# Dealing a routing computation over 28 channel groups instead of 16, scattering in fours, and converting expert weights four groups earlier

## The chip, the cores and the metric

One core of a Trainium2 chip runs one launch of the program. The metric is the device time of that launch in microseconds (us); lower is better.

## The reference, cut to what matters

Input `x` is 2 x 4096 tokens of 512 channels (8192 tokens). Both halves work on the layer-normed tokens `xn`.

```python
xn = layernorm(x)
# s: a long convolution per channel, from a sum of 16 decaying exponentials
q = 1 - sigmoid(delta) * sigmoid(alpha)
k[d, t] = sum_n p * beta * gamma * scale * q ** t
s = causal_conv(xn, k) + xn * omega
# g: two experts of eight per token, weights 8 x 512 x 512
vals, idx = top_k(xn @ Wg.T + bg, 2)
w = softmax(vals)
g = silu(sum(w * (xn @ We[idx].T + be[idx])))
out = x + s * g
```

## The kernel before, in words

The program is written engine by engine, with semaphores by hand; each engine runs its own list in order. PE is TensorE, DVE VectorE, ACT ScalarE, POOL GpSimd, SP SyncE. There are three stages.

**Stage 1** (to about 122 us) loads `x` in 64 tiles of 128 tokens, normalizes, transposes and computes the gate logits. It is not touched.

**Stage 2** is the convolution, over 64 groups g = 0 to 63 of eight channels each, 16 groups to a quarter q of the channels. For each group PE does `v_turn` (L1177), `within` (L1206: the part inside a block of 128 tokens, by Toeplitz tiles), `states` of the next group (L1191), and `before` (L1216: the part carried over from earlier blocks). It needs, per group:
- the Toeplitz tile, which ACT's queue loads from the scratch tensor `kr` (L216) and whose lower half ACT copies (`low_half`, L604). Up to group `LG0 * 4 - 1` three tiles rotate; after it a fourth, `TT[3]`, joins, whose memory the routing used until then;
- a copy of the group's tokens, `Xg`, by POOL (L427), ACT (L594) or DVE (L805);
- `carry` of DVE: two short scans (L790) and a product (L795) that give `rhs2`, for which `before` waits;
- ACT's `v_out` (L582), `power_copy` (L588) and `s_back` (L609), which writes the group's result `s` back to `XN`.

Groups 0 to `LG0 * 4 - 1` are straight code; the ones after it are a loop of four groups a pass, except for the last four. DVE also carries out the **routing** between carries: a list of parts (`then((...))`), one entry a group, that ends in `slot_ready` (L1003) and in the experts of each block of 128 slots. After `slot_ready` POOL scatters 64 tiles of token records to `slot_table` in DRAM (L431), 8 at a time on one semaphore, each batch waiting for the one before. SP then loads the table (L343).

During stage 2 the eight experts' weights are loaded into `stage` in halves (SP, L324), and split into two f16 parts each: ACT writes the high part (L630, one a group) and DVE the low part (L837). They are written over quarters 0 and 1 of `XN`, so `s` must have been stored to DRAM first (SP, `store_s`, L318, eight stores of 512 KB for a quarter, each waiting for that quarter's `s_back`).

**Stage 3** is the expert computation, 80 tiles of 128 slots: POOL gathers `x` (L469) and `s` (L475) by slot and scatters the output (L487); ACT and DVE prepare operands and combine; PE multiplies (L1264, L1273, L1277). The gathers of `s` wait for the stores of the last quarter.

Of the kernel before, what the change touches and what calls it, by code (L numbers as in the profile page):

```python
# [14 lines left out]
P = 128  # L15
D = 512
NB = 2
NT = 64
# [26 lines left out]

LG0 = 6

# [3 lines left out]
HP = P // 2  # L51
XD = 12


def program(nc, x, delta, alpha, beta, gamma, omega, weT, be, wgT, bg, cst, tok, out):
    f32, i32, bf16, f16 = mybir.dt.float32, mybir.dt.int32, mybir.dt.bfloat16, mybir.dt.float16
    ALU, ACT, AX = mybir.AluOpType, mybir.ActivationFunctionType, mybir.AxisListType
    with ExitStack() as ctx:
# [45 lines left out]
        last_round = sb("last_round", [P, 1], i32)  # L104
        carrier = sb("carrier", [1, 8])

# [86 lines left out]
        slot_ready, ab_ready, eo_done, eo_ready = sem("slot_ready"), sem("ab_ready"), sem("eo_done"), sem("eo_ready")  # L193
        sc_done = sem("sc_done")

# [9 lines left out]
        def col(c, n=1):  # L205
            return C[:, c:c + n]
# [48 lines left out]
        def _(sp):  # L255
# [70 lines left out]

            def quarter(q, m, stored):

                for r in range(2):
                    if q > 1 and not (isinstance(m, int) and q == 3 and m == 3 and r == 1):  # L330
                        half_expert(m + (4 * (q - 2) + r), 1 - r)
                    for j in stored[r]:
                        store_s(q - 1, j)
# [18 lines left out]
        def _(pool):  # L352
# [75 lines left out]

            def scatter(t):

                nc.gpsimd.indirect_dma_start(  # L431
                    out=table, out_offset=bass.IndirectOffsetOnAxis(ap=SLOT[:, t:t + 1], axis=0),
                    in_=TOK[:, t], in_offset=None).then_inc(sc_done, 16)

# [15 lines left out]
            pool.wait_ge(sc_done, 16 * NT)  # L450

# [68 lines left out]
        def _(act):  # L520
# [112 lines left out]
            def conv(i, split=False):  # L633
                for k in range(4):
                    g = i * 4 + k
                    left = NG - 1 - g if isinstance(g, int) else NG
                    if left >= 1:
                        v_out((k + 1) % 2, g + 1)
                    if split:
                        high_part(i - NG // 8, k)  # L640
# [12 lines left out]
            toeplitz_in(act, 2, 2)  # L653
            conv(0)
            act.wait_ge(m_ready, 1)
            nc.scalar.activation(ra[:, 4, :], ra[:, 3, :], ACT.Exp).then_inc(e_ready, 1)
            for i in range(1, XD // 4):
                conv(i)
            for i in range(XD // 4, LG0):
                conv(i)  # L660
            act.wait_ge(t_zero, 3)
            toeplitz_in(act, LG0 * 4 + 3, 3)
            looped(act, LG0, NG // 8, conv, peel=0)
            act.wait_ge(scl_ready, 1)
            for q in (0, 1):
                act.wait_ge(s_out[q], 16 * 8)
                looped(act, NG // 8 + 4 * q, NG // 8 + 4 * q + (4 if q == 0 else 3), lambda i: conv(i, True), peel=0)
            conv(NG // 4 - 1, True)

# [50 lines left out]
        def _(v):  # L720
# [93 lines left out]
            scan = flat(SCAN)  # L814
            HALF = NPAIR * NT // 2

# [98 lines left out]
            def running(h):  # L915

                V_.tensor_tensor_scan(scan[:, h * HALF:(h + 1) * HALF], col(C_ONE).to_broadcast([P, HALF]),
                                      flat(OH)[:, h * HALF:(h + 1) * HALF],
                                      scan[:, HALF - 1:HALF] if h else 0.0, ALU.mult, ALU.add)
                v.drain()  # L920
# [36 lines left out]

            def first_slot():

                V_.tensor_tensor(SCAN, SCAN, pr28[:, 3].unsqueeze(2).to_broadcast([P, NPAIR, NT]), ALU.add)  # L960
                v.drain()
# [15 lines left out]

            def own_pair():

                V_.tensor_tensor(SCAN, SCAN, OH, ALU.mult)  # L980
                v.drain()

            def slot():

                V_.tensor_reduce(SLF, SCAN.rearrange("p r t -> p t r"), AX.X, ALU.add)
                v.drain()
# [34 lines left out]
            then((logits,), (greatest, 0))  # L1021
            then((lowest, 1), (weight_scale,))
            then((without, 1), (greatest, 2))
            then((lowest, 5), (pair_number,))
# [3 lines left out]
            then((weights,), (weight, 0), (weight, 1))  # L1028
            then((slots,), (starts,))
            then((first_slot,))  # L1030
            then((own_pair,))
            then((slot,), (table_rows,))
            then((experts,))
            then()
            then()
            then((tile_experts,))
            while g < 24:
                then()
            with v.Fori(6, NG // 8) as i:
                for k in range(4):  # L1040
                    carry(i * 4 + k, k % 2)
                    if k != 2:
                        x_copy(i * 4 + (k + 1), (k + 1) % 2)

            def with_weights(e):
                for k in range(4):
                    carry(e * 4 + (NG // 2 + k), k % 2)
                    if k != 2 and not (isinstance(e, int) and k == 3):
                        x_copy(e * 4 + (NG // 2 + k + 1), (k + 1) % 2)
                    low_part(e, k)  # L1050
            looped(v, 0, NE - 1, with_weights, peel=0)
            with_weights(NE - 1)


# [59 lines left out]
        def _(pe):  # L1114
# [64 lines left out]
            def states(g, k, i):  # L1179

                if isinstance(g, int) and g < XD:
                    pe.wait_ge(xg_act if g % 2 else xg_pool, g // 2 + 1)
                elif k == 3:
                    pe.wait_ge(xg_act, i + (XD // 4 + 1))
                else:
                    pe.wait_ge(xg_dve, i * 3 + (k + 1 - XD // 4 * 3))
# [49 lines left out]
            def after(g):  # L1236
                if g == 0:
                    pe.wait_ge(wm_ready, 1)
                    nc.tensor.matmul(bank[1][:, 0:P], spread, ident, start=True, stop=True).then_inc(wm_done, 1)
                if g == 7:  # L1240
# [4 lines left out]
                if g == 14:  # L1245
                    pe.wait_ge(ab_ready, 1)
# [104 lines left out]
```

## Time and profile before

| | us |
|---|---|
| median of 3 runs | 815.95 (815.95 to 816.13) |
| profiled execution | 815.16 |
| its span, first to last instruction | 813.3 |
| stage 2, group 0's `before` to group 63's | 125.0 to 324.8 |

The span is a little shorter than the execution's own time, which also has what lies around the instructions. A group's pace is read from the starts of its four L1216 matmuls, the last thing PE does for a group.

### The profile page before, as it was taken

The numbers are of one execution on the slowest core, as the hardware profiler recorded it, in microseconds if no ns is written. First come the engines' busy times: TensorE is split into PE (matmuls) and PEld (weight loads), VectorE is DVE, ScalarE is ACT, GpSimd is POOL, SyncE is SP. The second block draws the span as 40 slices with busy tenths as digits, with TensorE's granted clock in tenths as the row PEclk, the third lists the DMA queues.
The fourth block names the chain that finished last, engine by engine and source line by source line (L and its number), as shares of the span: only waits on it lengthen the run. The fifth ranks groups of instructions, "written<-read, shape, count | busy, mean of one in ns | idle before, by whom it ended". The sixth has DMA issues, their size and how long they took to land.

```text
span 813.3 us, 26386 instructions
## 1 busy us (share of the span) xinstructions
PE 688.9 (85%) x8618; PEld 389.9 (48%) x8619; DVE 540.8 (66%) x1093; ACT 479.1 (59%) x925; POOL 461.6 (57%) x750
## 2 busy tenths in 40 slices
PE   0566676677888887779999999998999999999993
PEld 0454454555565555335454444444545455454451
DVE  4888758862356765257777777675777777777574
ACT  2466676645688887545655656554565565655562
POOL 5554231145665404176766677776677767766675
PEclk9999999988999999899999999999999999999998
DMA  7898842229569999743333333342333334333320
GB/s 218 250 262 250 239 132 81 71 68 295 142 175 266 292 338 287 222 124 101 106 101 107 101 109 115 122 131 91 99 114 121 106 115 124 128 118 99 112 72 25
DMA packets 134417, 122.52 MB, mean 151 GB/s; under 512 B 13771, under 2 KB 113355, under 8 KB 134240
## 3 DMA queue, kind: packets, MB, share of 16 engines
q1 hardware_dynamic: 79904, 54.95, 23.2%
q0 software_dynamic: 21728, 50.64, 20.3%
q10 hardware_dynamic: 32736, 16.26, 7.8%
q8 instruction: 33, 0.54, 0.3%
q14 instruction: 16, 0.13, 0.1%
HBM read 97.01 MB, written 38.93 MB: 167 GB/s over the span
## 4 chain that ended last, share of the span: by engine, by line
issue 26%; POOL 25%; PE 17%; DMA 9%; ACT 8%; DVE 7%; DVEq 3%; SPq 2%; POOLq 2%; ACTq 2%
POOL XN L469 8%; POOL R L475 6%; POOL out L487 4%; POOL carrier L422 3%; PE pair L1206 2%; PE bank L1273 2%; PE pair L1273 2%; DMA R<-in_weT 2%; ACT XN L536 2%; PE pair L1216 2%; DMA XN<-in_x 2%; DMA s_rows<-XN 2%; PE pair L1148 2%; DMA Q<-kr 2%; POOL Q L482 2%
## 5 line engine op out<-in xcount | busy, mean ns | idle before, releaser
L1273 PE MATMUL bank<-XN 128*128 x640 | 193.2, 384 | 0.0
L1273 PE MATMUL pair<-XN 128*128 x640 | 192.8, 383 | 0.0
L1277 PE MATMUL bank<-XN 128*128 x320 | 122.6, 383 | 0.0
L1277 PE MATMUL pair<-XN 128*128 x320 | 122.4, 382 | 0.0
L1074 DVE SCALAR_TENSOR_TENSOR Xg<-bank,RT,Tb 128x512 f32<-128x512 f32 x80 | 60.0, 750 | 92.1 <-PE pair L1277 90.2
L692 ACT ACTIVATE Tb<-XN,RT 128x512 f32 x160 | 106.8, 714 | 24.4 <-issue 19.6
L475 POOL DMA_INDIRECT R<-s_rows,Q x83 | 94.0, 1132 | 43.5 <-issue 25.9
L469 POOL DMA_INDIRECT XN<-in_x,Q x83 | 86.3, 1040 | 52.6 <-issue 52.6
L487 POOL DMA_INDIRECT out<-R,Q x80 | 88.0, 1100 | 46.0 <-issue 46.0
L685 ACT ACTIVATE XN<-bank 128x512 f16<-128x512 f32 x81 | 48.4, 597 | 107.6 <-PE bank L1264 99.1
L678 ACT ACTIVATE XN<-XN,RT 128x512 f32<-128x512 f32 x82 | 66.5, 812 | 72.7 <-DMA XN<-in_x,Q 72.2
L1273 PEld LDWEIGHTS pair<-XN 128*128 128x128 f16 x640 | 63.2, 99 | 77.4 <-issue 3.5
L1273 PEld LDWEIGHTS bank<-XN 128*128 128x128 f16 x640 | 63.2, 99 | 59.1 <-issue 2.5
L1137 PE MATMUL bank<-C,XN 128*128 128x128 f32 x256 | 43.7, 300 | 46.2 <-ACT Q L542 21.6
L431 POOL DMA_INDIRECT slot_table<-TOK,SLOT x64 | 66.0, 1031 | 18.3 <-issue 18.3
L1061 DVE SCALAR_TENSOR_TENSOR XN<-bank,XN 128x512 f16<-128x512 f32 x81 | 56.0, 691 | 23.5 <-ACT XN L685 17.2
L1067 DVE TENSOR_TENSOR Tb<-Tb 128x512 f32<-128x512 f32 x80 | 55.3, 692 | 23.8 <-ACT Tb L692 23.8
L609 ACT ACTIVATE XN<-pair 128x512 f32 (+1 forms) x64 | 38.0, 594 | 44.5 <-PE pair L1216 43.3
L1264 PE MATMUL bank<-C,XN 128*128 128x128 f32 x324 | 50.3, 278 | 14.7 <-ACT XN L678 12.0
L1080 DVE SCALAR_TENSOR_TENSOR Xg<-pair,RT,Xg 128x512 f32<-128x512 f32 x80 | 59.3, 741 | 0.1
L1090 DVE TENSOR_TENSOR R<-rhs,XN 128x512 f32<-128x512 f32 x80 | 55.4, 692 | 6.0
L1087 DVE TENSOR_TENSOR rhs<-rhs,R 128x512 f32<-128x512 f32 x80 | 54.7, 684 | 6.8 <-DMA R<-s_rows,Q 5.8
(166 smaller groups left out, 1117.0 us busy)
## 6 DMA issues: line engine op xcount, KB each, us to landing
XN<-in_x SPq DMA_DIRECT2D x64, 256.0 KB, 4.5
s_rows<-XN SPq DMA_DIRECT2D x32, 512.0 KB, 7.3
Tb<-kr ACTq DMA_DIRECT2D x34, 256.0 KB
R<-in_weT SPq DMA_DIRECT2D x16, 512.0 KB
Q<-kr ACTq DMA_DIRECT2D x28, 256.0 KB
Rg<-in_weT SPq DMA_DIRECT2D x16, 256.0 KB, 3.4
Q<-in_weT SPq DMA_DIRECT2D x16, 256.0 KB, 3.7
XN<-in_be SPq DMA_DIRECT2D x1, 2048.0 KB, 10.0
```

The lines of the kernel that those rows point to most:

```text
L431: nc.gpsimd.indirect_dma_start(out=table, out_offset=bass.IndirectOffsetOnAxis(ap=SLOT[:, t:t + 1], axis=0), in_=TOK[:, t], in_offset=None ...
L469: nc.gpsimd.indirect_dma_start(out=xg[b], out_offset=None, in_=x_rows, in_offset=bass.IndirectOffsetOnAxis(ap=gix[:, b, 0:1], axis=0), bou ...
L475: nc.gpsimd.indirect_dma_start(out=sg[b], out_offset=None, in_=s_dram, in_offset=bass.IndirectOffsetOnAxis(ap=gix[:, b, 1:2], axis=0), bou ...
L487: nc.gpsimd.indirect_dma_start(out=out_rows, out_offset=bass.IndirectOffsetOnAxis(ap=oix[:, b:b + 1], axis=0), in_=og[b], in_offset=None, ...
L678: nc.scalar.activation(xm[b % 2], xg[b], ACT.Identity, bias=TB[:, bass.ds(n, 1), 4], scale=TB[:, bass.ds(n, 1), 5]).then_inc(xm_ready, 1)
L692: last = nc.scalar.activation(to, BE[:, bass.ds(e, 1), :].rearrange("p o h -> p (o h)"), ACT.Copy, scale=TB[:, bass.ds(n, 1), f])
L1061: V_.scalar_tensor_tensor(out=xmT[b][:, 1], in0=bank[b][:, :], scalar=XS, in1=xmT[b][:, 0], op0=ALU.mult, op1=ALU.subtract).then_inc(xlo_r ...
L1074: V_.scalar_tensor_tensor(out=tt[b], in0=bank[2 + b][:, :], scalar=TB[:, bass.ds(n, 1), 6], in1=ba[b], op0=ALU.mult, op1=ALU.add).then_inc ...
L1080: V_.scalar_tensor_tensor(out=tt[b], in0=bank[4 + b][:, :], scalar=TB[:, bass.ds(n, 1), 7], in1=tt[b], op0=ALU.mult, op1=ALU.add).then_inc ...
L1090: V_.tensor_tensor(og[b], gg[b % 2], xg[b], ALU.add).then_inc(o_ready, 1)
L1273: nc.tensor.matmul(bank[y + b][:, :], xmT[b][:, 0, c * P:(c + 1) * P], W16[:, bass.ds(e, 1), f, c].rearrange("p o h -> p (o h)"), start=(c ...
L1277: last = nc.tensor.matmul(bank[y + b][:, :], xmT[b][:, 1, c * P:(c + 1) * P], W16[:, bass.ds(e, 1), 0, c].rearrange("p o h -> p (o h)"), s ...
```

## The change

Six edits go together.
- The routing list is cut from 12 long entries (and the experts') into 25 short ones: `running` in four scans instead of two, `first_slot`, `own_pair` and `slot` in halves. `slot_ready` comes with group 23 instead of 11. PE's three small matmuls for it move to after groups 0, 14 and 26 (were 0, 7, 14), and ACT's Exp to before group 12 (was 4).
- Since the routing holds `TT[3]`'s memory longer, `LG0` goes from 6 to 9: groups 24 to 35 become straight code with three rotating Toeplitz tiles.
- POOL copies `x` for the even groups up to 22 (was 10), which takes six copies off DVE.
- The scatters go in 16 batches of four on two semaphores; a batch waits for the one before the last.
- Weight conversions take groups 28 to 59 (were 32 to 63), ACT's and DVE's parts alike.
- SP's list is rewritten for that: quarter 1 is stored in pairs behind four loads (groups 32 to 37) instead of singly over 16 groups; the table is loaded behind all weight halves.

```diff
-LG0 = 6
+LG0 = 9
+W0 = 7
+EXP_AT, WM_AT, CUM_AT, EO_AT = 3, 0, 14, 26
+XP = 24
...
-            half_expert(0, 0)
-            looped(sp, 0, 4, lambda m: quarter(2, m, ([m * 2], [m * 2 + 1])))
-            for m, stored in enumerate((([0, 1], [2, 3]), ([4, 5], [6, 7]), ([], []), ([], []))):
-                quarter(3, m, stored)
-                if m == 2:
-                    sp.wait_ge(sc_done, 16 * NT)
-                    sp.dma_start(TB, table.rearrange("(p i) f -> p i f", p=P)).then_inc(s_tab, 16)
+            for e, r in ((0, 0), (0, 1), (1, 0)):
+                half_expert(e, r)
+            for j in range(4):
+                half_expert(1 + (j + 1) // 2, (j + 1) % 2)
+                store_s(1, j * 2)
+                store_s(1, j * 2 + 1)
+            for e, r in ((3, 1), (4, 0), (4, 1), (5, 0)):
+                half_expert(e, r)
...
+            half_expert(7, 1)
+            for done in sc_done:
+                sp.wait_ge(done, 8 * NT)
+            sp.dma_start(TB, table.rearrange("(p i) f -> p i f", p=P)).then_inc(s_tab, 16)
...
-            for g in range(0, XD, 2):
+            for g in range(0, XP, 2):
                 x_copy(g)
...
-            for i in range(NT // 8):
-                need(pool, sc_done, i * 128)
+            for i in range(NT // 4):
+                need(pool, sc_done[i % 2], i // 2 * 64)
                 then_dma(i)
-                for k in range(8):
-                    scatter(i * 8 + k)
+                for k in range(4):
+                    scatter(i * 4 + k, sc_done[i % 2])
...
-            HALF = NPAIR * NT // 2
+            PART = NPAIR * NT // 4
...
-                g += 1
-                if g >= XD and g % 4 != 3:
-                    x_copy(g, g % 2)
+                n = g + 1
+                if n >= XP and n % 4 != 3 or n > XD and n % 4 == 1:
+                    x_copy(n, n % 2)
                 for part, *args in parts:
                     part(*args)
+                if g >= W0 * 4:
+                    low_part(g // 4 - W0, g % 4)
+                g += 1
...
-            then((one_hot, 0), (one_hot, 1))
-            then((running, 0),)
-            then((running, 1), (cumulated,))
+            then((one_hot, 0))
+            then((one_hot, 1))
+            then((running, 0))
+            then((running, 1))
+            then((running, 2))
+            then((running, 3), (cumulated,))
```

On DVE, the routing between two carries. The rows run from group 4's carry (before) and group 8's (changed); `small`, `RT` and `Q` hold routing data, `SC` and `rhs` are the carry's.

```order
L790 SCALAR_TENSOR_TENSOR SC<-small,bank 128x32 [waits s1_done]
L790 SCALAR_TENSOR_TENSOR SC<-small,bank 128x32
L795 TENSOR_TENSOR rhs<-maskcq,SC 128x256 [waits s2_done]
L890 TENSOR_TENSOR Q<-C,small 128x896 x2
L790 SCALAR_TENSOR_TENSOR SC<-small,bank 128x32 [waits s1_done]
L790 SCALAR_TENSOR_TENSOR SC<-small,bank 128x32
L795 TENSOR_TENSOR rhs<-maskcq,SC 128x256 [waits s2_done]
L917 SCALAR_TENSOR_TENSOR RT<-C,Q 128x896
```

```order
L796 SCALAR_TENSOR_TENSOR SC<-small,bank 128x32 [waits s1_done]
L796 SCALAR_TENSOR_TENSOR SC<-small,bank 128x32
L801 TENSOR_TENSOR rhs<-maskcq,SC 128x256 [waits s2_done]
L896 TENSOR_TENSOR Q<-C,small 128x896
L796 SCALAR_TENSOR_TENSOR SC<-small,bank 128x32 [waits s1_done]
L796 SCALAR_TENSOR_TENSOR SC<-small,bank 128x32
L801 TENSOR_TENSOR rhs<-maskcq,SC 128x256 [waits s2_done]
L896 TENSOR_TENSOR Q<-C,small 128x896
L796 SCALAR_TENSOR_TENSOR SC<-small,bank 128x32 [waits s1_done]
L796 SCALAR_TENSOR_TENSOR SC<-small,bank 128x32
L801 TENSOR_TENSOR rhs<-maskcq,SC 128x256 [waits s2_done]
L923 SCALAR_TENSOR_TENSOR RT<-C,Q 128x448
```

A carry now stands behind every half of what stood between two carries before.

On SP, what follows the eight stores of quarter 0 (`s_rows` is `s` in DRAM, `R` holds the staged weights). Before:

```order
L324 DMA R<-in_weT 128x2x512 x2
L318 DMA s_rows<-XN 128x8x128 [waits o_ev]
L324 DMA R<-in_weT 128x2x512 [waits lo_ready]
L318 DMA s_rows<-XN 128x8x128 [waits o_ev]
L250 UNCONDITIONAL_BRANCH
```

And changed:

```order
L329 DMA R<-in_weT 128x2x512 x2
L329 DMA R<-in_weT 128x2x512 [waits lo_ready] x2
L323 DMA s_rows<-XN 128x8x128 [waits o_ev] x2
L329 DMA R<-in_weT 128x2x512 [waits lo_ready]
L323 DMA s_rows<-XN 128x8x128 [waits o_ev] x2
L329 DMA R<-in_weT 128x2x512 [waits lo_ready]
L323 DMA s_rows<-XN 128x8x128 [waits o_ev] x2
L329 DMA R<-in_weT 128x2x512 [waits lo_ready]
L323 DMA s_rows<-XN 128x8x128 [waits o_ev] x2
L329 DMA R<-in_weT 128x2x512 [waits lo_ready] x5
```

Quarter 1's stores move from one per weight half to two per weight half, as quarter 2's already were. On PE, the number of straight rows ahead of the loop grows; group 23 and the loop's entry before:

```order
L1206 MATMUL pair<-Xg,Q 32x64 [waits o_ev,t_low]
L1206 MATMUL pair<-Xg,Q 32x64 x31
L1191 MATMUL bank<-Xg,V 32x64 [waits s_ext,v_ev,xg_dve]
L1191 MATMUL bank<-Xg,V 32x64 x7
L1216 MATMUL pair<-rhs,Rg 128x256 [waits rhs2_ready]
L1216 MATMUL pair<-rhs,Rg 128x256
L250 UNCONDITIONAL_BRANCH
L250 ISA
```

In the changed kernel twelve more such groups (84 more rows) stand ahead of the same branch.

## Rows read from the trace of the kernel before

**Rows 1.** The page's part 1: busy us, share of the span, instructions.
```profile
PE 688.9 (85%) x8618; PEld 389.9 (48%) x8619; DVE 540.8 (66%) x1093; ACT 479.1 (59%) x925; POOL 461.6 (57%) x750
```

**Rows 2.** Stretches: busy us of PE, PEld, DVE, ACT, POOL; clock, DMA share, GB/s.
```profile
123.00:172.50 49.50, 32.13 (x1109) 23.47 (x1111) 43.73 (x115) 27.85 (x72) 7.63 (x8) 0.95 0.27 77
...
183.70:213.20 29.50, 21.71 (x689) 15.51 (x682) 9.30 (x30) 15.37 (x43) 17.82 (x20) 0.88 0.95 257
...
257.50:315.60 58.10, 47.91 (x1703) 33.60 (x1700) 37.89 (x95) 50.31 (x125) 14.71 (x18) 1.00 1.09 298
```

**Rows 3.** PE in order of time, L1216 of groups 0, 8, 15, 16, 24, 28.
```profile
124.99 0.70 PE L1216 MATMUL pair<-rhs,Rg 64*128 64x256 f32 x4
...
155.35 0.70 PE L1216 MATMUL pair<-rhs,Rg 64*128 64x256 f32 x4 [2.74 <-DVE rhs L795]
...
181.53 0.70 PE L1216 MATMUL pair<-rhs,Rg 64*128 64x256 f32 x4
...
183.72 0.70 PE L1216 MATMUL pair<-rhs,Rg 64*128 64x256 f32 x4
...
213.18 0.70 PE L1216 MATMUL pair<-rhs,Rg 64*128 64x256 f32 x4
...
224.79 0.70 PE L1216 MATMUL pair<-rhs,Rg 64*128 64x256 f32 x4
```

**Rows 4.** PE in order of time, L1216 of groups 36, 40, 60, 63.
```profile
246.19 0.70 PE L1216 MATMUL pair<-rhs,Rg 64*128 64x256 f32 x4
...
257.48 0.70 PE L1216 MATMUL pair<-rhs,Rg 64*128 64x256 f32 x4
...
315.63 0.70 PE L1216 MATMUL pair<-rhs,Rg 64*128 64x256 f32 x4
...
324.84 0.70 PE L1216 MATMUL pair<-rhs,Rg 64*128 64x256 f32 x4
```

**Rows 5.** PE in order of time: idle that no semaphore ended, and matmuls behind it.
```profile
198.77 0.53 PE L1206 MATMUL pair<-Xg,Q 128*32 128x64 f32 x9 [3.97 <-issue]
...
201.32 1.94 PE L1206 MATMUL pair<-Xg,Tb 128*32 128x64 f32 x64
...
205.19 1.10 PE L1206 MATMUL pair<-Xg,Tb 128*32 128x64 f32 x64
...
218.78 0.53 PE L1206 MATMUL pair<-Xg,Q 128*32 128x64 f32 x21 [1.20 <-issue]
```

**Rows 6.** DMA queue of instructions: stretches 184 to 213, then 257 to 313.
```profile
q8 instruction: 6, 0.10, 1.5%
q8 instruction: 1, 0.02, 0.1%
```

**Rows 7.** DVE in order of time: a carry, a scan, the same under a copy of POOL.
```profile
142.74 0.33 DVE L790 TENSOR_TENSOR_SCAN SC<-small,bank 128x32 f32<-128x32 f32 x2
...
143.51 2.02 DVE L917 TENSOR_TENSOR_SCAN RT<-C,Q 128x896 f32<-128x896 f32 x1
...
146.37 2.88 DVE L917 TENSOR_TENSOR_SCAN RT<-C,RT,Q 128x896 f32<-128x896 f32 x1
```

**Rows 8.** POOL in order of time: copy, first and last scatter, waits for DMA.
```profile
146.26 1.10 POOL L427 COPY Xg<-XN 128x512 f32<-128x512 f32 x1 [7.43 <-PE pair L1206]
...
171.00 1.37 POOL L431 DMA_INDIRECT slot_table<-TOK,SLOT  x1 [0.18 <-issue]
...
199.14 0.18 POOL L422 TENSOR_TENSOR carrier<-C 1x1 f32<-1x1 f32 x1 [5.59 <-DMA slot_table<-TOK,SLOT]
...
278.01 0.95 POOL L431 DMA_INDIRECT slot_table<-TOK,SLOT  x1 [0.30 <-issue]
...
344.69 1.00 POOL L475 DMA_INDIRECT R<-s_rows,Q  x1 [17.54 <-DMA s_rows<-XN]
```

**Rows 9.** SP's queue in order of time: the table's load, the last quarter's stores.
```profile
307.43 0.47 SPq L343 DMA_DIRECT2D RT<-slot_table  x1
...
326.27 11.92 SPq L318 DMA_DIRECT2D s_rows<-XN  x8
```

More of the change, by code:

```diff
@@ L325, in half_expert @@
                              .rearrange("p c o h -> p c (o h)")).then_inc(st_in[r], 16)
[L327 to L333, printed above, removed]
             for j in range(8):
                 store_s(0, j)
-            half_expert(0, 0)
-            looped(sp, 0, 4, lambda m: quarter(2, m, ([m * 2], [m * 2 + 1])))
-            for m, stored in enumerate((([0, 1], [2, 3]), ([4, 5], [6, 7]), ([], []), ([], []))):
-                quarter(3, m, stored)
-                if m == 2:
-                    sp.wait_ge(sc_done, 16 * NT)
-                    sp.dma_start(TB, table.rearrange("(p i) f -> p i f", p=P)).then_inc(s_tab, 16)
+            for e, r in ((0, 0), (0, 1), (1, 0)):
[6 more added lines that the diff above has]
+                half_expert(e, r)
+            for j in range(4):
+                half_expert(5 + (j + 1) // 2, (j + 1) % 2)
+                store_s(2, j * 2)
+                store_s(2, j * 2 + 1)
+            half_expert(7, 1)
+            for done in sc_done:
+                sp.wait_ge(done, 8 * NT)
+            sp.dma_start(TB, table.rearrange("(p i) f -> p i f", p=P)).then_inc(s_tab, 16)
             sp.wait_ge(s_out[2], 16 * 8)
@@ L653, in _ @@
             toeplitz_in(act, 2, 2)
[L654 to L660, printed above, removed]
+            for i in range(LG0):
+                if i == EXP_AT:
+                    act.wait_ge(m_ready, 1)
+                    nc.scalar.activation(ra[:, 4, :], ra[:, 3, :], ACT.Exp).then_inc(e_ready, 1)
+                if i == W0:
+                    act.wait_ge(scl_ready, 1)
+                    act.wait_ge(s_out[0], 16 * 8)
+                conv(i, i >= W0)
             act.wait_ge(t_zero, 3)
             toeplitz_in(act, LG0 * 4 + 3, 3)
[L663 to L668, printed above, removed]
+            looped(act, LG0, W0 + 4, lambda i: conv(i, True), peel=0)
+            act.wait_ge(s_out[1], 16 * 8)
+            looped(act, W0 + 4, W0 + NE, lambda i: conv(i, True), peel=0)
+            conv(NG // 4 - 1)
             act.wait_ge(s_tab, 32)
@@ L976, in experts, with own_pair, slot @@
                 v.drain().then_inc(ab_ready, 1)
[L978 to L980 removed]
+            def own_pair(h):
+                r = slice(h * NPAIR // 2, (h + 1) * NPAIR // 2)
+                V_.tensor_tensor(SCAN[:, r], SCAN[:, r], OH[:, r], ALU.mult)
                 v.drain()
[L983 to L985 removed]
+            def slot(h):
+                t = slice(h * NT // 2, (h + 1) * NT // 2)
+                V_.tensor_reduce(SLF[:, t], SCAN[:, :, t].rearrange("p r t -> p t r"), AX.X, ALU.add)
                 v.drain()
@@ L1014, in then @@
                 carry(g, g % 2)
-                g += 1
-                if g >= XD and g % 4 != 3:
-                    x_copy(g, g % 2)
+                n = g + 1
+                if n >= XP and n % 4 != 3 or n > XD and n % 4 == 1:
+                    x_copy(n, n % 2)
                 for part, *args in parts:
                     part(*args)
[L1021 to L1024, printed above, removed]
-            then((one_hot, 0), (one_hot, 1))
-            then((running, 0),)
-            then((running, 1), (cumulated,))
[L1028 to L1032, printed above, removed]
+                if g >= W0 * 4:
+                    low_part(g // 4 - W0, g % 4)
+                g += 1
+            then((logits,))
+            then((greatest, 0))
+            then((lowest, 1))
+            then((weight_scale,))
+            then((without, 1))
+            then((greatest, 2))
+            then((lowest, 5))
+            then((pair_number,))
+            then((one_hot, 0))
[4 more added lines that the diff above has]
+            then((running, 3), (cumulated,))
+            then((weights,), (weight, 0))
+            then((slots,))
+            then((starts,))
+            then((first_slot, 0))
+            then((first_slot, 1))
+            then((own_pair, 0))
+            then((own_pair, 1))
+            then((slot, 0), (weight, 1))
+            then((slot, 1))
+            then((table_rows,))
             then((experts,))
@@ L1036, in _, with conv @@
             then((tile_experts,))
-            while g < 24:
+            while g < LG0 * 4:
                 then()
-            with v.Fori(6, NG // 8) as i:
+            def conv(i, with_weights):
                 for k in range(4):
                     carry(i * 4 + k, k % 2)
-                    if k != 2:
+                    if k != 2 and not (isinstance(i, int) and k == 3):
                         x_copy(i * 4 + (k + 1), (k + 1) % 2)
[L1045 to L1052, printed above, removed]
+                    if with_weights:
+                        low_part(i - W0, k)
+            looped(v, LG0, W0 + NE, lambda i: conv(i, True), peel=0)
+            conv(NG // 4 - 1, False)
             v.wait_ge(s_tab, 32)
```

41 lines of the change are left out of this document (24 added, 17 removed).

## The prediction

> **What bounds the kernel now.** I read the page's busy times first [rows 1]: PE is busy 85% of the span, the others 57 to 66%; no engine has all of it, so the answer has to be read by stage. The change touches stage 2 alone. Does time saved there reach the end? The first gather of `s` starts at 344.69 after a 17.54 us wait for the stores of `s` [rows 8]; those eight stores are issued from 326.27, 1.4 us after group 63's last matmuls at 324.84 [rows 9, 4]. The store path is tied to group 63, so whatever moves group 63 moves stage 3 by as much, and stage 3 itself stays as it is. All that counts is when group 63 comes.
>
> Next the pace per group, from the starts of L1216 [rows 3, 4]. Groups 0 to 15 take 56.5 us for 15 steps, 3.77 each. 15 to 24 take 31.65 for nine, 3.52 each. 24 to 28 take 11.6, and 28 to 40 32.7. From 36 to 40, with weights and in the loop, it is 11.3 for four, 2.82 each; 28 to 36 takes 21.4, of which the first four, without weights, are then 10.1, 2.53 each. 40 to 60 take 58.15 (2.91 each) and 60 to 63 9.2. The fastest step in straight code is 15 to 16, 2.19 us. So there are two slow places ahead of group 24, with different causes.
>
> - Up to group 12 it is DVE. In 123.0 to 172.5 DVE is busy 43.7 of 49.5 us [rows 2], and PE waits for `rhs`, 2.74 us before group 8 [rows 3].
> - From 183.7 to 213.2 DVE is busy 9.3 of 29.5 us only, and the DMA share is 0.95 at 257 GB/s [rows 2]: quarter 0's stores. PE idles with nothing to wait for, 3.97 us ahead of 198.77, and behind it its matmuls run slower (64 take 1.94 us at 201.32 and 1.10 at 205.19; the granted clock of the stretch is 0.88) [rows 5, 2]. In this stretch PE's instruction queue carries six 16 KB packets, against one in 257 to 313, when the loop runs [rows 6]. I take these idles as PE waiting for its straight code to arrive: about one in three groups, 1.3 us each when DMA is light (1.20 at 218.78, in the loop's first pass) and up to 3.97 when it is full.
>
> **The change part by part.**
>
> *Routing spread (groups 0 to 23).* A carry holds DVE from 142.74 to 143.51, 0.77 us [rows 7]. In the 49.5 us stand 13 carries (10.0) and two copies of `x` (1.0); the routing's rest is 38.5, of which 1.3 is the experts' entry. In the changed kernel the same 37.2 stand ahead of `slot_ready`, plus five more instructions from the halving, at 0.1 each an estimate from the smallest gaps between these rows, 0.5; plus 24 carries, 18.5; plus three copies, 1.6. To this comes what POOL's copies cost DVE. The scan at 146.37 ran 2.88 us while POOL copied from 146.26; the same scan without took 2.02 [rows 7, 8]. Five such copies are within the 38.5 already; six more at 0.6 (0.86 is the upper case, nothing the lower, where DVE is not in such an instruction) are 3.6. Sum 61.4 over 24 groups: 2.56 each. The Trainium skill, SBUF — State Buffer, on the two separate sides of the memory, says that DVE and GpSimd take their shared port pair as an exclusive lock for a whole instruction; the trace agrees with a blocked 0.86 of a 1.10 us copy. By that rule alone, a full 1.1 for each of six, the sum would be 64.4, 2.68 a group.
>
> PE in straight code needs 2.19 plus one idle of 1.3 in three groups, 2.6. Both engines thus need about 2.6, and the idles of the one and the long entries of the other (the halves of `slot` with a weight come to 1.6 + 1.0 us) don't fall together. I take 2.8: 15 steps, 42.0 instead of 56.5, **-14.5**. Ends: 2.6, -17.5; 3.2, -8.5.
>
> *Groups 15 to 24.* Quarter 0's stores start with group 15's end and bring the same full DMA. The routing that now stands here is nine groups' share of DVE, about 24 us of 31.65, so it fits behind PE's stalls; the scatters are gone from here. **0**, between -2 and +3.
>
> *Groups 24 to 28.* Straight code 2.19 x 4 plus one idle, 10.1, against 11.6; with the experts' entry **-1**, between -1.5 and +1.
>
> *Groups 28 to 40.* This is what I think gives back. ACT and DVE carry the weights from 28: pace 2.82 as in 36 to 40, 33.9 against 32.7, +1.2. Groups 28 to 35 are now straight code, 36 to 39 the loop's first pass: about four fetch idles that the loop did not have here. Until group 32 the DMA is light, two at 1.3, 2.6. From 32 on, quarter 1's stores (4.2 MB) come within eight groups, with 2.1 MB of weights and 2.1 MB of Toeplitz tiles: 8.4 MB in 22.6 us would be 372 GB/s, where the fullest long stretch of before had 298 at a share of 1.09 [rows 2]. There a fetch idle costs more, up to the case at 198.77: 3.97 idle, and a group and a quarter at 1.94 instead of 1.10, about 2 more [rows 5]: 6 us. Two idles between 1.3 and 6, I take 3.2 each, 6.4. The denser stores themselves: groups 40 to 60, of which eight had quarter 2's stores just as dense, took 1.75 us more than 20 at 2.82; about half, 0.8. Sum 1.2 + 2.6 + 6.4 + 0.8 less 1 (straight code spares ACT the loop's register work) = **+10.0**. Ends: no idle seen at all, +1; four at 6, +25.
>
> *Groups 40 to 63.* The last four groups carry no weights: 2.82 against 2.53, and the weight loads are gone from beside the table's: **-1.5**, between -3 and 0.
>
> *Scatters.* They start with group 23, near 199 instead of 171. From 171.00 to 278.01 there are 64 in eight batches [rows 8]. One each 1.27 us, 81 us; 16 batch heads at 0.5, 8; a batch waits for the one before the last, issued 5 us earlier, where the longest wait for the very last was 5.59 [rows 8], so up to 1 us in some. They end near 295 and have landed by 301. The table was loaded at 307.43 before [rows 9]; SP now reaches it near group 56, about 301. **0**, hidden by the rest of stage 2. Uncovered they would cost what the table is late past group 60 by over 3 us.
>
> Sum -14.5 - 1 + 10 - 1.5 = -7.0; I round a microsecond up, as stalls on full DMA have only upper cases: -6.0. Against the profiled execution's 815.16 that is 809.2; the median of the runs shown is 0.8 above that execution, so 810.0.
>
> **The rivals.**
>
> *The fetch is hidden* and 28 to 40 cost +1 or +2: total -15 or so, 801. For it: in straight code only about every second packet of instructions has an idle behind it, and ACT is the slower engine once weights are converted. Against: the 3.97 us at full DMA. The Trainium skill, Runtime: NRT & Kernel Launch, on instruction fetch, calls the cost of crossing a 16 KiB block mostly hidden, and says kernels prefer full unrolling; the trace has idles of 1.2 to 3.97 us where such packets go.
>
> *Full DMA starves the straight groups* (slower). In groups 32 to 35 three Toeplitz tiles rotate, not four, under twice the stores, and the instruction packets share those engines. Each such event costs up to 6 us; from 17 us given back in 28 to 40, about three events, the change is a loss. With four the total is +9, 825. For it: all eight of quarter 0's stores did just that in 184 to 213. Against: there they came in one burst; here in pairs.
>
> *The routing still binds groups 0 to 15* at 3.2 a group: -8.5 instead of -14.5, total 0, no change.
>
> *The table comes late.* If scatters, under fuller DMA, took 1.6 us each, they would end near 315, the table land at 322, and the first tiles be some 3 us late: total -3 or worse.
>
> **How the numbers follow.** My forecast, between 804 and 814, has 0.54; fetch hidden 0.14; no net change 0.13; starved 0.14; late table and the rest 0.05. A measurement of this kernel can tell about 0.2%, 1.6 us. Faster 0.68, same 0.13, slower 0.19. The range 802.5 to 817.5 leaves out the deep end of the starved case and half of the hidden one.
>
> **What would show it.** Group 15 at 165 to 169 and group 24 near 199 (rather than 181.5 and 213.2); DVE's entries one each between carries, with PE waiting for `rhs` seldom over 1 us. Group 28 near 209. Then idles on PE without releaser in groups 28 to 39, eight more 16 KB packets there, group 40 near 251. Group 63 near 319. The last scatter near 295, the table's load near 301. I am wrong if group 15 is later than 172, if groups 28 to 40 take under 36 or over 50 us, or if stage 3 no longer follows group 63 by the same 19.9 us to the first gather of `s`.

## The result and the profile after

| | before | changed |
|---|---|---|
| median of 20 runs each, us | 817.59 | 821.15 |
| lowest to highest | 814.07 to 822.39 | 815.85 to 828.07 |
| profiled execution; its span | 815.16; 813.3 | 828.07; 826.3 |

The ratio is 1.004, 95% interval 1.002 to 1.0059: slower by 0.4%. Forecast was 810.0 against 815.95, a ratio of 0.993, so both the number and its sign are wrong. The profiled execution of the changed kernel is the slowest of its 20, so the same kernel was profiled again (first experiment), and its numbers stand as a second value below.

On the page's busy times little stands out [rows 1]: PE has 7 us more for the same instructions, POOL 19 us.

```profile
PE 696.4 (84%) x8618; PEld 392.9 (48%) x8619; DVE 537.3 (65%) x1092; ACT 479.6 (58%) x925; POOL 480.3 (58%) x764
```

So again by groups. In the changed kernel the last matmuls of a group stand in L1241 (L1216 before), the Toeplitz ones in L1231 (L1206), the next group's states in L1216 (L1191). PE in order of time, the L1241 of groups 0, 15, 24, 28, 40, 60 and 63, which answer to [rows 3, 4]:

```profile
127.42 0.70 PE L1241 MATMUL pair<-rhs,Rg 64*128 64x256 f32 x4
...
171.04 0.70 PE L1241 MATMUL pair<-rhs,Rg 64*128 64x256 f32 x4
...
205.91 0.70 PE L1241 MATMUL pair<-rhs,Rg 64*128 64x256 f32 x4
...
215.94 0.70 PE L1241 MATMUL pair<-rhs,Rg 64*128 64x256 f32 x4
...
264.18 1.23 PE L1241 MATMUL pair<-rhs,Rg 64*128 64x256 f32 x4
...
322.44 0.70 PE L1241 MATMUL pair<-rhs,Rg 64*128 64x256 f32 x4
...
333.73 0.70 PE L1241 MATMUL pair<-rhs,Rg 64*128 64x256 f32 x4
```

| groups | before | changed | again | forecast for the changed |
|---|---|---|---|---|
| 0 to 15 | 56.5 | 43.6 | 43.1 | 42.0 |
| 15 to 24 | 31.7 | 34.9 | 34.3 | 31.7 |
| 24 to 28 | 11.6 | 10.0 | 9.9 | 10.6 |
| 28 to 40 | 32.7 | 48.2 | 44.8 | 42.7 |
| 40 to 63 | 67.4 | 69.6 | 70.9 | 65.9 |
| 0 to 63 | 199.8 | 206.3 | 203.0 | 192.8 |

The gain up to group 15 came. It was given back in three places, most of all in 28 to 40. The stretches of the changed kernel in numbers (columns as in [rows 2]), groups 0 to 15, 15 to 24 and 28 to 40:

```profile
127.40:171.00 43.60, 36.05 (x1286) 26.19 (x1279) 31.27 (x90) 32.12 (x84) 8.74 (x8) 1.00 0.33 94
171.00:205.90 34.90, 23.99 (x772) 17.43 (x765) 20.82 (x62) 17.25 (x48) 4.81 (x6) 0.90 0.81 221
215.90:264.20 48.30, 34.27 (x1030) 24.72 (x1022) 23.39 (x58) 31.28 (x78) 38.83 (x44) 0.88 0.85 232
```

And groups 28 to 40 before:

```profile
224.80:257.50 32.70, 28.73 (x1026) 20.18 (x1022) 20.38 (x54) 28.03 (x73) 20.48 (x22) 1.00 0.82 210
```

The same 1,022 weight loads of PE take 15.6 us longer. PE is busy 5.5 us more at a granted clock of 0.88 instead of 1.00, and idle 10 us more. What ended its idle time is the second view: the waits of PE in this stretch, changed kernel, then before (us in total, times, longest).

```profile
PE pair L1231 <- issue: 5.1, 3, 2.8
PE bank L1216 <- issue: 4.7, 2, 3.2
PE bank L1198 <- issue: 2.4, 1, 2.4
PE pair L1241 <- issue: 0.8, 1, 0.8
```

```profile
PE bank L1191 <- issue: 0.2, 1, 0.2
```

"Issue" means that no semaphore ended it: seven such idles, 13.0 us, against 0.2. The DMA queue q8, which carries instructions, moved eight 16 KB packets in the stretch (there is no row of this queue in 28 to 40 of before):

```profile
q8 instruction: 8, 0.13, 1.1%
```

Single idles, PE in order of time. They cut a run of matmuls in its middle, as 13 of 16 here:

```profile
219.22 0.48 PE L1231 MATMUL pair<-Xg,Q 128*32 128x64 f32 x19 [1.53 <-issue]
...
225.31 0.47 PE L1198 MATMUL bank<-C,Rg 128*128 128x128 f32 x1 [2.40 <-issue]
...
241.45 0.58 PE L1231 MATMUL pair<-Xg,Q 128*32 128x64 f32 x26 [2.78 <-issue]
...
259.71 0.67 PE L1216 MATMUL bank<-Xg,V 128*32 128x64 f32 x13 [3.23 <-issue]
```

They stand at fixed places of the code. The second profile of the same kernel has an idle ahead of the same matmul each time, at a different length:

```profile
215.79 0.48 PE L1231 MATMUL pair<-Xg,Q 128*32 128x64 f32 x19 [0.87 <-issue]
...
235.82 0.58 PE L1231 MATMUL pair<-Xg,Q 128*32 128x64 f32 x26 [2.65 <-issue]
...
253.93 0.67 PE L1216 MATMUL bank<-Xg,V 128*32 128x64 f32 x13 [1.90 <-issue]
```

Counted in matmuls (85 a group), the seven idles of the first profile lie 123 to 126 apart, once 252. Eight packets for twelve groups are one for each 128 matmuls. A wait for data has no reason to keep to that spacing, or to fall inside a run that waits for nothing; the arrival of the next packet of code has.

Two more places. In 15 to 24 PE waited 2.89 us for a Toeplitz tile. Near the end of stage 2, between groups 60 and 61, it waited 3.71 us for one whose load was late at ACT; SP had issued the 2 MB load of the biases (`XN<-in_be`, L351) at 314.03. PE, ACT and SP in order of time:

```profile
198.25 1.93 PE L1231 MATMUL pair<-Xg,Tb 128*32 128x64 f32 x64 [2.89 <-ACT Tb L611]
...
327.12 1.54 PE L1231 MATMUL pair<-Xg,Tb 128*32 128x64 f32 x64 [3.71 <-ACT Tb L611]
```

```profile
326.44 0.63 ACT L611 ACTIVATE Tb<-Tb 64x512 f32<-64x512 f32 x1 [4.34 <-DMA Tb<-kr]
```

```profile
310.05 0.56 SPq L349 DMA_DIRECT2D RT<-slot_table  x1
...
314.03 0.36 SPq L351 DMA_DIRECT2D XN<-in_be  x1
```

Before, that load was issued at 314.12, the same moment by the clock, but there the work was between groups 59 and 60, the latter at 315.63 [rows 4], and no tile came late behind it; here it was between 57 and 58, two groups back, with more tiles still to come:

```profile
314.12 0.47 SPq L345 DMA_DIRECT2D XN<-in_be  x1
```

What worked shows in DVE, in order of time around group 8: two scans of the carry, half of an entry of the routing, the next carry.

```profile
148.10 0.33 DVE L796 TENSOR_TENSOR_SCAN SC<-small,bank 128x32 f32<-128x32 f32 x2
...
148.86 1.08 DVE L896 TENSOR_TENSOR Q<-C,small 128x896 bf16<-128x896 f32 x1
...
150.81 0.33 DVE L796 TENSOR_TENSOR_SCAN SC<-small,bank 128x32 f32<-128x32 f32 x2 [0.86 <-PE bank L1216]
```

DVE now waits for PE. The waits of PE from group 0 to group 15, before and then after:

```profile
PE pair L1216 <- DVE rhs L795: 8.9, 6, 2.7
PE bank L1191 <- DVE Xg L805: 5.2, 2, 3.8
PE bank L1191 <- issue: 2.3, 2, 1.3
PE pair L1206 <- issue: 0.7, 1, 0.7
```

```profile
PE bank L1216 <- issue: 4.5, 6, 1.3
PE pair L1231 <- issue: 2.9, 4, 0.9
```

The waits for DVE, 14.1 us, are gone; issue idles rose from 3.0 to 7.4, ten of them beside nine packets, none longer than 1.3 us, at a DMA share of 0.33.

### The profile page after: what moved, and what is told of

Same layout as the page of the kernel before. It is cut to its first block, busy times and chain, and to the rows that moved or that the text cites. A ratio compares the mean times of both kernels' runs of the same rounds, so it can differ in the third digit from the quotient of the medians.

```text
span 826.3 us, 26191 instructions
## 1 busy us (share of the span) xinstructions
PE 696.4 (84%) x8618; PEld 392.9 (48%) x8619; DVE 537.3 (65%) x1092; ACT 479.6 (58%) x925; POOL 480.3 (58%) x764
## 4 chain that ended last, share of the span: by engine, by line
issue 30%; POOL 24%; PE 19%; DMA 10%; ACT 7%; SPq 3%; DVE 2%; POOLq 2%; ACTq 1%; DVEq 1%
POOL XN L476 9%; PE pair L1231 5%; POOL out L494 4%; POOL R L482 4%; POOL carrier L428 3%; PE pair L1241 3%; DMA Tb<-kr 3%; DMA XN<-in_x 2%; PE bank L1216 2%; ACT XN L543 2%; PE pair L1169 2%; POOL Q L489 2%; POOL Q L472 2%; DMA Q<-kr 2%; ACT Q L549 1%
## 5 line engine op out<-in xcount | busy, mean ns | idle before, releaser
L494 POOL DMA_INDIRECT out<-R,Q x80 | 97.0, 1213 | 44.7 <-issue 44.7
L482 POOL DMA_INDIRECT R<-s_rows,Q x83 | 90.2, 1087 | 45.9 <-issue 25.8
L1158 PE MATMUL bank<-C,XN 128*128 128x128 f32 x256 | 45.1, 307 | 46.9 <-ACT Q L549 21.7
L1289 PE MATMUL bank<-C,XN 128*128 128x128 f32 x324 | 51.9, 283 | 14.5 <-ACT XN L684 11.6
L616 ACT ACTIVATE XN<-pair 128x512 f32<-128x512 f32 (+1 forms) x64 | 38.0, 594 | 42.9 <-PE pair L1241 42.0
## 6 DMA issues: line engine op xcount, KB each, us to landing
XN<-in_be SPq DMA_DIRECT2D x1, 2048.0 KB, 12.1
```

The costliest lines, as they stand in the source:

```text
L482: nc.gpsimd.indirect_dma_start(out=sg[b], out_offset=None, in_=s_dram, in_offset=bass.IndirectOffsetOnAxis(ap=gix[:, b, 1:2], axis=0), bou ...
L494: nc.gpsimd.indirect_dma_start(out=out_rows, out_offset=bass.IndirectOffsetOnAxis(ap=oix[:, b:b + 1], axis=0), in_=og[b], in_offset=None, ...
```

## Experiments

The ratios are against the kernel before on the same chip, with 95% intervals. None leaves out any part of the computation. "Packets" are those of the instruction queue.

### The changed kernel again

> The changed kernel once more, unchanged, for a second profile and a ratio beside the others. The first profile has groups 28 to 40 at 48.3 us (32.7 before) with 13 us of PE idle that no semaphore ended, and its stage 3 was 4 us longer than before. If code fetching is the cause, groups 28 to 40 again take 44 to 50 us; if that profile was only an unlucky execution, they come in under 40. If stage 3's extra 4 us is not the change's, it is smaller or gone here. Ratio 1.002 to 1.006 either way.

Median 819.44, ratio 1.0017 (0.9988 to 1.0046), an interval that holds 1: the change is at best worth nothing. Its profile (819.47 us) has the stretches of the table above: the same gain and the same three losses. The late tile near the end is there too (ACT in order of time):

```profile
321.51 0.63 ACT L611 ACTIVATE Tb<-Tb 64x512 f32<-64x512 f32 x1 [5.79 <-DMA Tb<-kr]
```

From group 63 to the end of the span it took 488.7 us, against 492.6 in the first profile and 488.5 before. Group 0 comes 2.4 us later than before in the first profile and 0.9 in this one. Neither part was changed, so some 6 us of the first profile's 828 are spread between executions; stretches are compared, not ends.

### The loop from group 28 on, and the fourth tile back

```diff
-LG0 = 9
+LG0 = 6
+LS = 7
+LP = 7
...
+                    if isinstance(g, int) and g == LG0 * 4:
+                        act.wait_ge(t_zero, 3)
+                        toeplitz_in(act, LG0 * 4 + 3, 3)
...
-            for i in range(LG0):
+            for i in range(LP):
                 conv(i)
-            looped(pe, LG0, NG // 4 - 1, conv, peel=0)
+            looped(pe, LP, NG // 4 - 1, conv, peel=0)
```

`LG0` now sets the rotation of the tiles alone, `LS` the straight passes of ACT and DVE, `LP` those of PE.

> The changed kernel, but straight code ends with group 27 on all engines, and the fourth Toeplitz tile joins at group 27; everything else as changed. Theory F (PE's straight code arrives late when the DMA engines are full): eight groups fewer of it, so some five 16 KB packets fewer, groups 28 to 40 fall from 48 to 37 to 41 us and the time by 7 to 10 us, to a ratio of 0.992 to 0.996 to before. Theory S (quarter 1's dense stores and the weights starting at 28 are what costs, by late tiles and late weights): the time falls by under 2 us, ratio over 1.000.

Median 811.87, ratio 0.9933 (0.9913 to 0.9952). Groups 28 to 40, its stretch, its queue and its only issue wait:

```profile
213.80:248.30 34.50, 29.34 (x1027) 20.64 (x1020) 22.29 (x57) 29.09 (x74) 27.94 (x31) 1.00 0.93 269
```

```profile
q8 instruction: 2, 0.03, 0.5%
```

```profile
PE bank L1220 <- issue: 0.2, 1, 0.2
```

The same stores, weights and scatters run here, at a fuller DMA (0.93 against 0.85), and the stretch takes 34.5 us instead of 44.8 to 48.2, at a clock of 1.00. So neither the denser stores nor the earlier weights cost much. It is the straight code or the three tiles, which the next one separates. Not all of the 10 to 14 us stays won: 24 to 28 took 13.5 us instead of 10.0 and 40 to 44 took 14.4 instead of 11.8. By the medians (811.87 against 819.44) the shorter code of all engines and the fourth tile are worth 7.6 us.

### Four tiles, but PE straight through group 35

```diff
-LP = 7
+LP = 9
```

> The kernel of the run before, with its fourth tile and its short lists on ACT and DVE, but PE's code is straight through group 35 as in the changed kernel. Theory F: all of the gain of the shorter code is lost again, groups 28 to 40 at 45 to 50 us, ratio within 0.2% of the changed kernel's. Theory T (three rotating tiles were too few in groups 28 to 35): this keeps the gain of the run before, within 2 us.

Median 817.16, ratio 0.9991 (0.9966 to 1.0017). Groups 28 to 40 take 45.0 us in its profile, which at 822.54 us is an execution well above the median, and PE's waits are back:

```profile
217.50:262.50 45.00, 33.68 (x1027) 23.98 (x1020) 24.08 (x58) 31.05 (x77) 35.84 (x41) 0.90 0.90 240
```

```profile
PE pair L1235 <- issue: 4.5, 4, 1.8
PE pair L1245 <- issue: 3.1, 1, 3.1
PE bank L1220 <- issue: 2.8, 3, 1.9
```

The fourth tile is there, and of the 7.6 us of medians 5.3 are gone again, for eight groups of PE that are straight instead of looped. So PE's straight code is most of it. What the third tile, ACT's and DVE's code share between them is the other 2.3 us, which the intervals can't tell from nothing.

### The kernel before with PE straight through group 35, and through group 59

```diff
-            for i in range(LG0):
+            for i in range(9):
                 conv(i)
-            looped(pe, LG0, NG // 4 - 1, conv, peel=0)
+            looped(pe, 9, NG // 4 - 1, conv, peel=0)
```

(In the second, `range(NG // 4 - 1)` and no loop.)

> The kernel before, with one edit: PE's straight code goes on through group 35 instead of 23 (tiles, weights, stores, routing and scatters as before). Theory F: groups 24 to 40 took 44.3 us; up to group 32 the DMA is light, so idles of about 1.3 us, then 2 to 4 us each in 32 to 40: 6 to 12 us longer, ratio 1.007 to 1.014. Theory S: under 2 us longer, ratio under 1.003.

> The kernel before, with PE's code straight through group 59 (36 groups more than before, about 24 packets of 16 KB). A dose for Theory F: eight packets cost 11 us in groups 24 to 40 when the code was straight through 35. If each packet under full DMA engines costs the same, 24 cost 33 us or more, ratio 1.035 to 1.050, and idles without releaser go on through groups 40 to 60, where there was none. If they are hidden once the pace is set by ACT, ratio under 1.020.

Through 35: median 829.38, ratio 1.0137 (1.0114 to 1.016). Through 59: 843.13, 1.0311 (1.0262 to 1.036). Nothing but the form of PE's code is different, neither its work nor the waits that are programmed. Groups 28 to 40 of the one, and 40 to 60 of the other:

```profile
224.00:266.30 42.30, 32.73 (x1028) 23.08 (x1020) 20.80 (x54) 28.41 (x73) 21.46 (x24) 0.92 0.69 191
```

```profile
q8 instruction: 8, 0.13, 1.2%
```

```profile
268.20:340.30 72.10, 54.91 (x1702) 39.27 (x1701) 39.03 (x95) 50.38 (x125) 11.94 (x15) 0.88 0.82 229
```

```profile
q8 instruction: 13, 0.21, 1.1%
```

```profile
PE pair L1206 <- issue: 12.5, 9, 2.5
```

12.0 us for 8 packets, 25.0 for 21 (22 in 28 to 60, where before had 1): 1.5 and 1.2 us a packet. That is less than the 33 us that were expected for the second. In the pair ahead of these it was 5.3 for 6 (8 against 2), 0.9.

### The biases not before group 60

```diff
             sp.wait_ge(s_out[2], 16 * 8)
+            sp.wait_ge(o_ev, NG - 4)
             sp.dma_start(BE, be.rearrange("e h -> (e h)").partition_broadcast(P)
```

> The changed kernel, but SP also waits for 60 finished groups before it issues the 2 MB load of the biases. In three of the four profiles with conversions from group 28 the last Toeplitz tiles came 4.3 to 5.8 us late, with that load issued near group 57 instead of 60. Theory B (the bias load, which now comes three groups earlier against the groups, delays them): that wait goes, groups 40 to 63 fall from 69.5 to 70.9 to 65 to 67 us, the time by 3 to 5 us, ratio 0.997 to 1.000. Theory N (those tiles are late for another reason, the table's load or the 'fetch' packets): no change over 1.5 us.

> Both edits: straight code ends with group 27, and the bias load waits for group 59. If the two causes are separate and all of what was given back, this is the sum: 7.5 us for the shorter code and 3 to 5 for the biases, ratio 0.988 to 0.991, groups 28 to 40 at 34 to 36 us and 40 to 63 at 67 to 69. If the late tiles are noise, it equals the shorter code alone, 0.993.

Added to the changed kernel: 821.07, 1.0031 (1.0002 to 1.0059), no gain that the measurement tells. Its profile has the late tile gone: groups 40 to 63 take 67.4 us, as before. But 15 to 24 took 36.5 there, and the part behind group 63 took 493.8, so in this execution's sum it doesn't show. For the changed kernel the forecast of this run, 3 to 5 us, missed.

Added to the kernel with the loop from 28: 807.16, ratio **0.9871** (0.9839 to 0.9903), against 0.9933 without; the intervals just part. Groups 40 to 63 took 68.8 us instead of 73.0. Groups 15 to 24 took 31.2, 28 to 40 35.6. In this kernel 40 to 44 is the slow spot, 14.1 us: ACT waits there for a weight half, copies the lower half of group 43's Toeplitz tile behind it, and PE starts right when that copy ends (ACT, then PE, in order of time). So this idle of PE, though the view puts it down to issue, is most likely a wait for the tile and not for code; the kernel without the held biases has the same pair, 2.06 us.

```profile
254.09 0.72 ACT L642 ACTIVATE XN<-R,scl 128x512 f32 x1 [2.16 <-DMA R<-in_weT]
...
255.03 0.63 ACT L616 ACTIVATE Q<-Q 64x512 f32<-64x512 f32 x1
```

```profile
255.71 1.94 PE L1236 MATMUL pair<-Xg,Q 128*32 128x64 f32 x64 [2.31 <-issue]
```

The next ones start from this kernel.

### Quarter 0's stores one a group

```diff
             for j in range(8):
+                sp.wait_ge(o_ev, GPQ + j)
                 store_s(0, j)
```

> The kernel before this in the list, with quarter 0's eight stores issued one a group, behind groups 15 to 22, instead of in one burst. If full DMA engines lengthen the fetch idles (Theory F), the idles of groups 15 to 24 (7 to 9 us in five profiles) fall to 3 to 5 us and that stretch from 31 to 35 us to 27 to 29: 3 to 5 us less, ratio 0.983 to 0.987. If the idles there depend on the code alone and not on the stores, it stays within 1 us.

808.29, ratio 0.9851 (0.982 to 0.9882): the same as without. Groups 15 to 24 fell from 31.2 to 28.8 us, but 24 to 28 rose from 10.7 to 16.9, where a Toeplitz tile now came late (ACT waited 4.27 us for its load). Pacing only moved the place. The issue idles of 15 to 24 were to fall to 3 to 5 us; they were 6.4, against 5.5 without.

### Quarter 1's stores thinner

```diff
+            for e, r, stored in ((1, 1, [0]), (2, 0, [1]), (2, 1, [2]), (3, 0, [3, 4]), (3, 1, [5, 6]), (4, 0, [7]),
+                                 (4, 1, []), (5, 0, [])):
```

> The kernel with straight code to group 27 and the late bias load (ratio 0.987), but quarter 1's eight stores spread as 1, 1, 1, 2, 2, 1 behind six weight halves instead of in four pairs. There groups 40 to 44 took 14.2 us (11.3 before), with ACT waiting 2.2 us for a weight half and PE idle 2.3 us. If the pairs make the half late, 40 to 44 falls to 11.5 to 12.5 and the time by 1.5 to 3 us, ratio about 0.984. If the last store then lands after group 44 needs it, ACT waits for it there and it stays at 0.987.

807.68, ratio 0.9889 (0.9856 to 0.9922): no difference. Groups 28 to 40 take 35.4 (35.6 without), 40 to 44 13.4 (14.1).

### Weights in groups 32 to 63, as before

```diff
-W0 = 7
+W0 = 8
```

> The same base, with the weight conversions in groups 32 to 63 as before the change. On record the earlier start is worth 1.5 us at the end (groups 60 to 63 without weights) and costs 1.2 at the front (groups 28 to 31 with them), so an even trade: within 1.5 us of the base. If weights meeting quarter 1's pairs of stores in groups 32 to 40 was the dear part, this is faster by 2 to 4 us, since both then start together either way but the bias load and table stand further from it; if the last groups matter more, slower by up to 3.

(ACT's and DVE's loops are cut accordingly.) 806.84, ratio 0.9876 (0.9838 to 0.9915): no difference. Groups 28 to 40 take 34.4 and 40 to 63 68.4, against 35.6 and 68.8. The earlier conversion buys nothing that shows.

### POOL's copies back to DVE

```diff
-XP = 24
+XP = 12
```

> The changed kernel, with the copies of x for the even groups 12 to 22 back on DVE (one part undone). Priced on record at 3.6 us of port lock against six copies of 0.6 us, an even trade: within 1.5 us of the changed kernel either way, groups 12 to 24 the same within the spread. If the lock costs a full 1.1 us each, this is faster by up to 3 us; if DVE is the one that binds there and the lock costs little, slower by up to 3.

On the changed kernel: 819.58, ratio 1.0003 (0.9978 to 1.0029), against 1.004 and 1.0017 for the same kernel with `XP = 24`; the intervals overlap. Groups 12 to 24 took 41.0 us, against 42.2 and 41.6. No difference that the measurement tells, so the six copies may well cost DVE what they take off it.

### Scatters in eights on one semaphore

```diff
-            for i in range(NT // 4):
-                need(pool, sc_done[i % 2], i // 2 * 64)
+            for i in range(NT // 8):
+                need(pool, sc_done[0], i * 128)
                 then_dma(i)
-                for k in range(4):
-                    scatter(i * 4 + k, sc_done[i % 2])
+                for k in range(8):
+                    scatter(i * 8 + k, sc_done[0])
```

> The same base, with the scatters again in batches of eight on one semaphore. They start near 197 and took 107 us before, so they end near 305 and have landed by 311; SP then loads the table at 311 instead of 294.5, and the biases behind it. Group 60 stands at 306, and the first tiles' operands are wanted near 316. If a late table costs what it is late past group 60 by over 3 us, as on record, this is 2 to 6 us slower than the base; if the rest of stage 2 still hides it, within 1 us.

812.04, ratio 0.9934 (0.9907 to 0.9962), some 5 us worse, the intervals just apart. The last scatter starts at 310.87 (288.44 with fours), the table is loaded at 312.97, and the first gather of `x` comes at 317.97, where it stood at 309.59 (POOL in order of time, with eights, then with fours):

```profile
310.87 0.96 POOL L441 DMA_INDIRECT slot_table<-TOK,SLOT  x1 [0.30 <-issue]
...
317.97 1.06 POOL L479 DMA_INDIRECT XN<-in_x,Q  x1 [0.66 <-issue]
```

```profile
309.59 1.06 POOL L481 DMA_INDIRECT XN<-in_x,Q  x1 [0.66 <-issue]
```

ACT's first wait for gathered `x` is 9.59 us.

Groups 40 to 63 did not change (67.9), so the loss is behind group 63: to the first gather of `s` it took 24.7 us instead of 19.0. With the routing dealt over 28 groups, the fours are needed.

## Why the prediction was wrong

Two steps failed. In groups 28 to 40 the price of straight code, idles and slower matmuls together, was put at 9.0 us and measured 18.5 (13.5 again). In groups 40 to 63 a gain of 1.5 was forecast from weights that end earlier, and 2.2 (3.5) were lost behind the biases' load. A third, 15 to 24, was put at 0 and measured +3.2 (+2.6), for a cause that stays open. Groups 0 to 63 took 13.5 us more than the forecast's 192.8, and 10.1 again: 28 to 40 5.5 (2.1), 40 to 63 3.7 (5.0), 15 to 24 3.2 (2.6), 0 to 15 1.6 (1.1), 24 to 28 -0.6 (-0.7). None of the three signs of being wrong was reached (group 15 at 171.0, 28 to 40 at 48.2 and 44.8, 19.3 us to the first gather of `s`). The steps missed nearly all to the same side, so their sum left a range that none of them would have left alone.

**Right: only stage 2 counts, and it is tied to group 63.** From group 63 to the first gather of `s` it took 19.3 us, 19.9 before.

**Right: routing spread.** Forecast -14.5, measured -12.9 and -13.4. DVE binds no longer; PE sets the pace at 2.9 a group, by idles of its code. The forecast had one idle of 1.3 in three groups, 6.5 us; there were ten short ones with 7.4 (nine with 6.7), so the total was right and the form not. The price of POOL's copies is not contradicted: moving six of them back changed nothing that shows, and by the forecast's own prices they are an even trade (six copies off DVE at about 0.5, and 0.6 of blocking for each on POOL).

**Groups 15 to 24: forecast 0, measured +3.2 and +2.6.** That is the upper end of my range, once just past it. In the first profile PE waited 2.89 us for a late tile, in the second it didn't, so the tile doesn't explain both. The seven profiles whose PE code is straight through 35 or further had 32.0 to 36.7 us here, the five with the loop from 28 and unpaced stores 31.2 to 32.0, with the same instructions in the stretch. The issue idles don't tell them apart (5.3 to 8.9 us against 5.5 to 8.7). This I can't explain; it stays open.

**Groups 24 to 28: forecast -1, measured -1.6.**

**Groups 28 to 40: the mechanism was right, its size was not.** Forecast +10.0, measured +15.6 and +12.1. I put in four fetch idles, two at 1.3 and two at 3.2 with their slower matmuls, 9.0 in all. There were seven idles with 13.0 us (again: five with 8.4), and PE's matmuls took 5.5 us more. Two errors lie in it. The count: I took one idle in three groups, but eight packets go in twelve groups, and five to seven of them had an idle behind them. The slower matmuls: I had counted about 2 us of them at each of the worst idles only; over the stretch they came to 5.5 (5.1). The other terms of this step were as small as priced: with the loop back and all stores, weights and scatters in place the stretch took 34.5 us, +1.8. No run prices the 1 us taken off for ACT's register work by itself.

**Groups 40 to 63: forecast -1.5, measured +2.2 and +3.5.** Here the step itself was wrong. I costed weights and the table, but not the biases that stand behind them in SP's list. They go out some two groups earlier in the work than before, and a tile behind their 2 MB comes late: PE waits 3.7 us in the first profile and 5.2 in the second. Of the five profiles with weights from 28 and the biases not held, four have such a wait between groups 60 and 61, of 3.7 to 5.2 us, and one has 1.8 us for a tile a little earlier; of the six that hold them none waits there for over 0.9 us. Holding them to group 60 gave the stretch back in the profile (67.4). In the medians it shows only with the loop from 28 (0.9933 to 0.9871), not on the changed kernel. The gain of the last groups from having no weights may be there and is of no use: 60 to 63 took 8.9 us without and 9.9 with them, but the run with weights up to 63 was as fast.

**The scatters and the table.** The first scatter came at 205.18 (199 forecast), the last at 293.61 (295), the table's load at 310.05 (301), hidden as forecast. That it is hidden comes from the batches of four; with eights it showed.

**Which rival came true.** "Full DMA starves the straight groups", with chance 0.14, named the place and the loss, with up to 25 us, but half of its reason falls: three tiles instead of four cost nothing that shows, since the kernel with four tiles and straight code lost 5.3 of the 7.6 us as well. What starves is PE's code. "The fetch is hidden" is refuted: PE's code alone, made straight, costs 1.2 to 1.5 us for each 16 KB in the kernel before. The Trainium skill, Runtime: NRT & Kernel Launch, under instruction fetch mechanics, calls the cost of a 16 KiB boundary mostly hidden and says that kernels prefer full unrolling where possible. The medians here (ratios 1.0137 and 1.0311) disagree for PE under this DMA load.

**A version that beats both.** The change with PE, ACT and DVE looped from group 28, the fourth tile from group 24 on, and the biases held to group 60: 807.16, 0.9871 (0.9839 to 0.9903). Its thinner, paced and later-weight variants can't be told from it.

## What to carry to other kernels

- Count straight code as a transfer. TensorE, running through its instructions as fast as it does here, waited for them at a DMA share of 0.33 too (7.4 us over nine packets) and longer at 0.85 to 0.90 (13.0 and 8.4 us over eight). Keep such an engine in a loop where the DMA engines are full. A gain in one stage can be lost by what has to be unrolled to get it.
- When an in-order queue's list is rewritten, look at every entry behind the edit, above all the large one that waits for little: measured by the work's progress rather than by the clock, it may move earlier.
- Look where an idle without a releaser stands. In the middle of a run of matmuls, at the same matmul in every profile, it was code; at the start of a run, with another engine's copy ending just then, it was that copy.
- Spreading an engine's side work in pieces between its due work did what it should, 13 us; and a difference of half a per cent needs stretches of several profiles, since the same code behind group 63 took 486.5 to 493.8 us in these, without the run with scatters in eights.

## What the runs showed of the hardware

- Eight 16 KB packets go for twelve straight groups, so four groups are about 43 KB of PE's code. The loop of four groups ran its passes with none (28 to 40 of before) or one (40 to 60) such packet: so the loop's code, about as long if it takes as much as four straight groups, was run again without being fetched again. The Trainium skill, Runtime: NRT & Kernel Launch, under instruction fetch mechanics, gives PE an instruction memory of 128 KiB, refilled in blocks of 16 KiB. The trace agrees with that. The same section also calls the memory only two lines of 16 KiB; with that the trace doesn't agree for PE.
- Fetch idles can have a second cost. In 28 to 40 the granted clock was 1.00 without idles and 0.88 with 13.0 us of them, the longest 3.2; 64 matmuls behind an idle took up to 1.94 us instead of 1.10, as at the lower of the engine's two levels, 1.2 and 2.4 GHz. In groups 0 to 15, with ten idles of at most 1.3 us, it stayed at 1.00.
